# Biases by column-tiled row products turned on VectorE, the value bias folded in f32r passes, and buffers of its own for the first context, in a two-block cross-attention kernel

### What does this kernel compute?

```python
# x, ctx: [64, 128, 256] f32.  _ln: layer norm with gain and shift
# block 0: 16 heads of 64
qn, kn, vn = _ln(q, ln_q_g, ln_q_b), _ln(k, ln_k_g, ln_k_b), _ln(v, ln_v_g, ln_v_b)   # q = x, k = v = ctx
qh, kh, vh = (einsum('btd,hed->bhte', n, W) for n, W in ((qn, Wq), (kn, Wk), (vn, Wv)))
p = softmax((einsum('bhte,bhse->bhts', qh, kh) + rel_bias[idx]) / scale)
x = q + (p @ vh).transpose(0, 2, 1, 3).reshape(B, T, H * HS) @ fc_w.T + fc_b
h = _ln(x, ln2_g, ln2_b)
x = x + gelu(h @ W1.T + b1) @ W2.T + b2
# block 1: 16 query heads of 16, one key/value head, window mask
attn = softmax(mask((x @ Wq + bq) @ (ctx @ Wk + bk).T * s)) @ (ctx @ Wv + bv) @ Wo + bo
gate = silu(concat([attn, x]) @ Wg + bg)
out = attn * gate + x * (1 - gate)
x_hat = out * rsqrt(mean(out * out) + EPS) * rms_w
return x_hat - mean(x_hat, axis=1)
```

### Which lines change?

`bias_mm` multiplied each 128x128 block of a raw weight as the standing operand with one column, the shift. Now the shift, repeated over 32 columns, is the standing operand in each of four column tiles, and the raw weight moves; the bias comes out as rows, which VectorE turns with a 32x32 block transpose. `fold_bv` has its standing operand split into f32r parts in `hidS`, and does three passes in place of two f32 products. The first group's context has its statistics, tokens and raw data in buffers of its own (`first_*`, in `x1`), and is normalized on VectorE, not GpSimd. The order of calls and the banks for the start and groups 0 to 2 are new on all engines; the loop from group 3 is the same but for the waits of its first round. Diff, cut:

```diff
 def bias_mm(bank, slot, count, shift, n, *drains):
-    for c in range(NC_F):
-        last = pe.matmul(bank[:, c:c + 1], stage[slot][:, c * P:(c + 1) * P], shift[:, n:n + 1],
-                         start=(n == 0 and c == 0), stop=(n == KD - 1), skip_group_check=True)
+    by_block = stage[slot].rearrange("p (c j a) -> p j c a", j=NB, a=BLOCK)
+    for j in range(NB):
+        last = pe.matmul(bank[j * BLOCK:(j + 1) * BLOCK, 0:NC_F * BLOCK],
+                         shift[:, n:n + 1].broadcast_to([P, BLOCK]), by_block[:, j, :, :],
+                         start=(n == 0), stop=(n == KD - 1), skip_group_check=True)
...
 def fold_bv(bank, *drains):
     for c in range(NC_F):
-        for part in (HI, LO):
-            last = pe.matmul(bank[:, 0:D], bcol[:, c, :], f32(wfc[:, part, c, :]),
-                             start=(c == 0 and part == HI), stop=(c == NC_F - 1 and part == LO))
+        last = mm3(bank[:, 0:D], lambda part: bv_parts[:, part, c, :], lambda part: wfc[:, part, c, :],
+                   c == 0, c == NC_F - 1)
...
+turned_bias = gate[:, 0:NC_F * BLOCK:BLOCK]
+def turn_bias(bank, count):
+    till.wait_ge("bias_mm", count)
+    if count > KD:
+        till.wait_ge("bias", count // KD - 1 if count < 8 else 4)
+    dve.transpose(gate[:], bank[:, 0:NC_F * BLOCK]).then_inc(sem["bias_turned"], 1)
+    till.wait_ge("bias_turned", count // KD)
 def bias_out(dst, bank, count, scale):
-    till.wait_ge("bias_mm", count)
-    dve.tensor_scalar(dst[:], bank[:, 0:NC_F], scale, None, ALU.mult).then_inc(sem["bias"], 1)
+    turn_bias(bank, count)
+    dve.tensor_scalar(dst[:], turned_bias, scale, None, ALU.mult).then_inc(sem["bias"], 1)
 def spread_bv():
-    dve.tensor_copy(bcol, bv[:].unsqueeze(2).broadcast_to([P, NC_F, P])).then_inc(sem["bcol"], 1)
+    in_columns = bv[:].unsqueeze(2).broadcast_to([P, NC_F, P])
+    dve.tensor_copy(bv_parts[:, HI, :, :], in_columns).then_inc(sem["bv_hi"], 1)
+    till.wait_ge("bv_hi", 1)
+    dve.tensor_tensor(bv_parts[:, LO, :, :], in_columns, f32(bv_parts[:, HI, :, :]), ALU.subtract).then_inc(
+        sem["bcol"], 1)
+def first_c_less():          # first_c_norm (mult) and first_c_lo follow in the same manner
+    till.wait_ge("first_raw", 16)
+    till.wait_ge("first_in", 16)
+    dve.tensor_tensor(by_batch(normed[:]), by_batch(first_raw), by_token(0, stat_of), ALU.subtract)
...
 # SyncE
-cols_in()
 tokens_x(0)
+cols_in()
 weight_in(SOFT0, t["wq_t"][0:P, :])
 weight_in(SOFTT0, t["wq_t"][P:2 * P, :])
+tokens_c(0)
 weight_in(HID, t["wk_t"][0:P, :])
-out_x(0)
 weight_in(SOFTT1, t["wk_t"][P:2 * P, :])
 weight_in(SOFT1, t["wv_t"][0:P, :])
+consts_in()
+out_x(0)
+weight_in(SOFT0, t["wv_t"][P:2 * P, :], ("w_lo", 1), ("bias_mm", 1))
+out_c(0)
 in_x(0)
 raw_x(0)
-consts_in()
-weight_in(SOFT0, t["wv_t"][P:2 * P, :], ("w_lo", 1), ("bias_mm", 1))
+in_c(0)
+raw_c(0)
 weight_in(SOFTT0, half_of(t["fc_t"], 0), ("w_lo", 2), ("bias_mm", 2))
...
 # TensorE; before:
-bias_mm x6, proj_q(0, 0), proj_q_lo(0), bias_mm(banks[5], SOFTT1, 2, shifts[3], 0), fold_bv(banks[4]),
-proj_k(0, 0), proj_k_lo(0), kv_k(0), scores(0, 0), proj_k(0, 1), kv_v(0), proj_q(0, 1),
-bias_mm(banks[5], SOFT1, 2, shifts[3], 1), scores(0, 1), proj_q(0, 2), proj_k(0, 2), proj_v(0, 0), pv(0, 0)
+bias_mm x6, kv_k(0), proj_q(0, 0), proj_k(0, 0), proj_q_lo(0), proj_k_lo(0), kv_v(0), scores(0, 0),
+proj_q(0, 1), proj_k(0, 1), bias_mm(banks[0], SOFTT1, 2, shifts[3], 0), scores(0, 1),
+bias_mm(banks[0], SOFT1, 2, shifts[3], 1), proj_v(0, 0), proj_q(0, 2), fold_bv(banks[4]), proj_k(0, 2), pv(0, 0)
...
 # VectorE
 stats_x(0)
 moments_x(0)
+stats_c(0)
+moments_c(0)
+bias_out(bq, banks[5], 2, -SCALE0)
 var_x(0)
-flip_x(0)
 weight_lo_scaled(... wq[:, part, 0, :] ..., 1)
 weight_lo_scaled(... wq[:, part, 1, :] ..., 2)
 weight_lo_scaled(... wk[:, part, 0, :] ..., 3)
+scale_bq1()
+flip_x(0)
+bias_out(bk, banks[1], 4, 1.0)
 weight_lo_scaled(... wk[:, part, 1, :] ..., 4)
+var_c(0)
+flip_c(0)
+scale_rel()
 weight_lo_scaled(... wv[:, part, 0, :] ..., 5)
+bias_out(bv, banks[0], 6, 1.0)
 weight_lo_scaled(... wv[:, part, 1, :] ..., 6)
+spread_bv()
+first_c_less()
+first_c_norm()
+first_c_lo()
...
```

More of the change, by code:

```diff
@@ L289, in raw_x @@
                     return
-                if g >= 1:
+                if g == 1:
+                    till.wait_ge("x_lo", 1)
+                elif g >= 2:
                     till.wait_ge("c_less", g)
@@ L897, in tensor_program @@
[L897 to L907, removed]
@@ L918, in tensor_program @@
[L918 to L928, removed]
@@ L941, in tensor_program @@
[L941 to L957, removed]
-            mlp_in(0, 3, banks[4], ("k_out", 8))
-            proj_v(1, 2, banks[0], ("hid_out", 1))
-            mlp_out(0, 0, 0, banks[7], ("hid_out", 2))
-            mlp_out(0, 0, 1, banks[7])
-            scores(1, 3, (banks[2], banks[0]), (("q_out", 8),), (("v_out", 7),))
@@ L1007, in tensor_program @@
-            proj_q(2, 3, banks[1], ("min1", 8))
-            mlp_in(1, 0, banks[6], ("min0", 21))
-            proj_k(2, 3, banks[5], ("h_lo", 2))
-            mlp_in_lo(1, banks[6])
+            bias_mm(banks[5], SOFT0, 1, shifts[0], 0)
+            bias_mm(banks[5], SOFTT0, 1, shifts[0], 1)
+            bias_mm(banks[1], HID, 1, shifts[1], 0)
+            bias_mm(banks[1], SOFTT1, 1, shifts[1], 1)
+            bias_mm(banks[0], SOFT1, 1, shifts[2], 0)
+            bias_mm(banks[0], SOFT0, 2, shifts[2], 1)
@@ new lines, in tensor_program @@
+            kv_k(0, banks[6])
+            proj_q(0, 0, banks[3])
+            proj_k(0, 0, banks[2])
+            proj_q_lo(0, banks[3])
+            proj_k_lo(0, banks[2])
+            kv_v(0, banks[6])
+            scores(0, 0, (banks[7], banks[4]))
+            proj_q(0, 1, banks[5], ("bias", 1))
+            proj_k(0, 1, banks[1], ("bias", 2))
+            bias_mm(banks[0], SOFTT1, 2, shifts[3], 0, ("bias", 3))
+            scores(0, 1, (banks[2], banks[3]), (("k_out", 1),), (("q_out", 1),))
@@ new lines, in tensor_program @@
+            bias_mm(banks[0], SOFT1, 2, shifts[3], 1)
+            proj_v(0, 0, banks[7], ("min0", 1))
+            proj_q(0, 2, banks[5], ("q_out", 2))
+            fold_bv(banks[4], ("min0", 2))
+            proj_k(0, 2, banks[1], ("k_out", 2))
+            pv(0, 0, banks[2], ("min0", 3))
+            scores(0, 2, (banks[7], banks[3]), (("v_out", 1),), (("min0", 4),))
+            proj_q(0, 3, banks[5], ("q_out", 3))
+            proj_v(0, 1, banks[1], ("k_out", 3))
+            proj_k(0, 3, banks[7], ("min0", 5))
@@ new lines, in tensor_program @@
+            fc(0, 0, banks[3], ("min0", 6))
+            wo_wg(banks[5], 0, ("q_out", 4))
+            wo_wg(banks[5], 1)
+            pv(0, 1, banks[4], ("bias", 4))
+            fc_lo(0, 0, banks[3])
+            scores(0, 3, (banks[1], banks[2]), (("v_out", 2),), (("o_lo", 1),))
+            proj_v(0, 2, banks[7], ("k_out", 4))
+            proj_q(1, 0, banks[1], ("min0", 7))
+            fc(0, 1, banks[3])
+            kv_k(1, banks[7], ("v_out", 3))
+            pv(0, 2, banks[6], ("kv_turn", 1))
@@ new lines, in tensor_program @@
+            proj_v(0, 3, banks[2], ("min0", 8))
+            fc(0, 2, banks[3])
+            proj_k(1, 0, banks[4], ("o_lo", 2))
+            proj_q_lo(1, banks[1])
+            proj_k_lo(1, banks[4])
+            fold_bo(banks[5], ("w_lo", 14))
+            scores(1, 0, (banks[1], banks[2]), (("q_out", 5),), (("v_out", 4),))
+            proj_k(1, 1, banks[4], ("k_out", 5))
+            pv(0, 3, banks[1], ("min0", 9))
+            fc_lo(0, 1, banks[3])
+            proj_q(1, 1, banks[2], ("min0", 10))
@@ new lines, in tensor_program @@
+            proj_v(1, 0, banks[6], ("o_lo", 3))
+            scores(1, 1, (banks[4], banks[2]), (("k_out", 6),), (("q_out", 6),))
+            fc_lo(0, 2, banks[3])
+            proj_k(1, 2, banks[6], ("v_out", 5))
+            proj_q(1, 2, banks[4], ("min0", 11))
+            fc(0, 3, banks[3])
+            kv_v(1, banks[7])
+            fc_lo(0, 3, banks[3])
+            pv(1, 0, banks[2], ("min0", 12))
+            scores(1, 2, (banks[1], banks[0]), (("o_lo", 4),), (("bias", 5),))
+            proj_v(1, 1, banks[4], ("q_out", 7))
@@ new lines, in tensor_program @@
+            proj_q(1, 3, banks[6], ("k_out", 7))
+            proj_k(1, 3, banks[3], ("x1", 1))
+            turn_h(0, banks[1], ("min0", 13))
+            fc(1, 0, banks[0], ("min0", 14))
+            mlp_in(0, 0, banks[2], ("o_lo", 5))
+            mlp_in_lo(0, banks[2])
+            fc_lo(1, 0, banks[0])
+            mlp_in(0, 1, banks[1], ("h_lo", 1))
+            pv(1, 1, banks[3], ("k_out", 8))
+            mlp_in(0, 2, banks[4], ("v_out", 6))
+            proj_v(1, 2, banks[2], ("hid_out", 1))
@@ new lines, in tensor_program @@
+            mlp_in(0, 3, banks[6], ("q_out", 8))
+            mlp_out(0, 0, 0, banks[1], ("hid_out", 2))
+            mlp_out(0, 0, 1, banks[1])
+            scores(1, 3, (banks[5], banks[2]), (("bias", 6),), (("v_out", 7),))
```

(288 more changed lines are left out.)

447 lines of the change are left out of this document (209 added, 238 removed).

### What does the profiler show before the change?

The page is one execution under the profiler, slowest core; times in us unless marked ns, Lnnn a source line. Parts: engine busy times, 40 slices in busy tenths (PEclk is TensorE's granted clock), DMA queues, the critical chain, the costliest instruction groups (busy, mean ns, idle before and its releaser), DMA issues.

```text
span 1910.7 us, 55139 instructions
## 1 busy us (share of the span) xinstructions
PE 1864.4 (98%) x18732; PEld 1724.0 (90%) x18732; DVE 1513.2 (79%) x6779; ACT 1538.8 (81%) x5586; POOL 1295.8 (68%) x1330
## 2 busy tenths in 40 slices
PE   8999999999999999999999999999999999999984
PEld 8899999999999999999999999999999999999873
DVE  5667888888888888888888888888888888878864
ACT  3688888888888888888888888888888888888864
POOL 3547777667777767776767777766777776777654
PEclk9999999999999999999999999999999999999987
DMA  5533454454444444444444444444444444444332
GB/s 191 136 89 99 120 119 118 100 122 103 121 121 111 106 112 115 112 118 111 114 109 115 107 119 120 117 102 119 103 124 120 111 106 113 110 118 107 88 88 56
DMA packets 215274, 214.50 MB, mean 112 GB/s; under 512 B 29904, under 2 KB 197456, under 8 KB 214992
## 3 DMA queue, kind: packets, MB, share of 16 engines
q1 hardware_dynamic: 214992, 210.97, 44.4%
HBM read 67.23 MB, written 9.44 MB: 40 GB/s over the span
## 4 chain that ended last, share of the span: by engine, by line
PE 94%; DMA 1%; DVE 1%; ACT 1%; SPq 1%; issue 1%; POOL 1%; ACTq 0%; DVEq 0%; POOLq 0%
PE bank L539 11%; PE bank L540 11%; PE bank L541 11%; PE bank L557 8%; PE bank L553 8%; PE bank L554 8%; PE bank L710 7%; PE bank L723 7%; PE bank L545 4%; PE bank L835 4%; PE bank L848 3%; PE bank L546 3%; PE bank L549 3%; PE bank L563 2%; PE bank L611 2%; PE bank L571 1%
## 5 line engine op out<-in xcount | busy, mean ns | idle before, releaser
L2395 ACT ACTIVATE soft<-soft,row_min 128x128 f32<-128x128 f32 x1024 | 397.8, 394 | 17.1 <-DVE row_min L1524 16.8
L2473 ACT ACTIVATE soft<-soft,row_min 128x128 f32<-128x128 f32 x1024 | 397.5, 394 | 12.7 <-DVE row_min L1632 12.6
L225 DVE STREAM_TRANSPOSE turned<-soft 128x512 f32<-128x512 f32 x512 | 349.2, 692 | 10.8 <-POOL soft L2929 4.6
L2929 POOL TENSOR_TENSOR soft<-soft,inv_sum 128x512 f32<-128x512 f32 x256 | 267.4, 1046 | 130.2 <-DVE inv_sum L1532 125.6
L2938 POOL TENSOR_TENSOR soft<-soft,inv_sum 128x512 f32<-128x512 f32 x256 | 264.9, 1045 | 96.2 <-DVE inv_sum L1641 96.1
L1524 DVE CUSTOM_DVE_ANT_0 soft<-bank,relb 128x128 f32<-128x128 f32 x1024 | 231.7, 284 | 65.2 <-PE bank L710 64.8
L1632 DVE CUSTOM_DVE_ANT_0 soft<-bank,winb 128x128 f32<-128x128 f32 x1024 | 226.7, 285 | 16.0 <-PE bank L835 13.4
L2395 ACT ACTIVATION_READ_ACCUMULATOR soft<-soft,row_min 128x1 f32 x1024 | 196.7, 192 | 0.0
L2473 ACT ACTIVATION_READ_ACCUMULATOR soft<-soft,row_min 128x1 f32 x1024 | 195.8, 191 | 0.0
L1595 DVE TENSOR_TENSOR hidS<-hid,hidS 128x1024 fp32r<-128x1024 f32 x64 | 121.1, 1892 | 71.2 <-ACT hidS L2444 69.0
L710 PE MATMUL bank<-kT,qT 64*128 64x128 f32 x2048 | 148.7, 285 | 0.8 <-issue 0.4
(11 more groups left out here) (236 smaller groups left out, 6578.4 us busy)
## 6 DMA issues: line engine op xcount, KB each, us to landing
soft<-turned SPq DMA_DIRECT2D x1024, 128.0 KB, 2.8
tokens<-stats_by_row SPq DMA_DIRECT2D x64, 256.0 KB, 3.4
tokens<-in_x SPq DMA_DIRECT2D x32, 256.0 KB, 3.1
raw<-in_x_t SPq DMA_DIRECT2D x32, 256.0 KB, 2.8
tokens<-in_ctx SPq DMA_DIRECT2D x32, 256.0 KB, 2.8
raw<-in_ctx_t SPq DMA_DIRECT2D x32, 256.0 KB, 2.9
x<-in_x SPq DMA_DIRECT2D x32, 256.0 KB, 3.2
out<-gate SPq DMA_DIRECT2D x63, 128.0 KB, 3.2
```

Source lines behind the costliest of these rows:

```text
L225: return eng.transpose(turned[:, slot, :, s % 2, :, :].rearrange("p j h b -> p h j b"), soft[:, s, :, :].rearrange("p h (j a) -> p h j a", ...
L2395: last = act.activation(soft[:, s, h, :], soft[:, s, h, :], ACT.Exp, bias=row_min[:, s, h:h + 1], scale=-1.0, accum_out=row_sum[:, s, h:h ...
L2473: last = act.activation(soft[:, s, h, :], soft[:, s, h, :], ACT.Exp, bias=row_min[:, s, h:h + 1], scale=-1.0, accum_out=row_sum[:, s, h:h ...
L2929: pool.tensor_tensor(soft[:, m % NS0, :, :], soft[:, m % NS0, :, :], inv_sum[:, m % NS0, :].unsqueeze(2).broadcast_to([P, QUAD, SEQ]), ALU ...
```

### How long did it take before?

| | |
|---|---|
| median, lowest, highest | 1914.33, 1911.34, 1915.15 us |
| profiled execution | 1912.47 us, span 1910.7 us |
| TensorE matmul busy | 1864.4 us (98%) |
| TensorE weight load busy | 1724.0 us (90%) |
| ScalarE, VectorE, GpSimd busy | 1538.8 (81%), 1513.2 (79%), 1295.8 us (68%) |
| DMA | 214.50 MB, mean 112 GB/s |

### What was predicted before the run?

TensorE, 98% busy, bounds the kernel. First scores 11.7 us earlier, net 10.8 us after the work behind them, less about 1 us for lost filler, leaves 10 us off 1914.33 us: 1904.5 us, 8 in 10 between 1898 and 1911.

### Did it help?

The edit hardly moved the run time (-0.48%).

The changed kernel takes 1903.72 us (median of four runs, 1902.11 to 1905.46) against 1912.84 us for the kernel before (four runs, 1911.03 to 1915.15): a ratio of 0.9952, 95% interval 0.9935 to 0.9969, so 6 to 12 us faster. The 1914.33 us above, from which the forecast starts, is the median of three of these four runs. The two profiled executions differ by 7.0 us (spans 1910.7 and 1903.7 us).

A forecast was written before the change was run, and what follows sets the result against it.

The forecast's parts named there:

- TensorE's work falls by some 25 us, most of it not time: Start of the kernel: cheaper bias calls and value fold take some 25 us of work off TensorE, not all of it time.
- A bias call costs 0.72 us, up to twice that while the engine is slow: Bias calls on TensorE: 8 passes of 256 columns, 0.72 us against 3.43 us, twice that while the engine is slow.
- x and context land at 21 to 23 us, projections start near 26, scores near 32: Start: loads behind the value weights land at 21 to 23 us; projections near 26, first scores near 32, 11.7 us earlier.
- Behind the scores, fold and one more bias call cost a net 0.9 us: After first scores: fold adds 2.9 us, another bias call 0.7 us, the existing one shrinks by 2.7 us; net lead 10.8 us.
- Less filler behind the scores gives back about 1 us: Between first scores and first transposed softmax, 13.5 us apart before: less filler work loses about 1 us of the lead.
- The rival, late statistics that hold back the first projections until 40 us: Start: x and context statistics leave later, projections wait until 40 us, groups 0 to 2 stall 8 us; about 1920 us, slower 0.04.

### Why was the prediction right, and where its steps were off?

The main cause of the gain is the form of the bias products. With the column form put back alone in the changed kernel the time is 1911.53 us, a ratio of 0.9998 (0.9987 to 1.0009) to the kernel before, where the changed one has 0.9952 (0.9935 to 0.9969). The f32r fold and the own buffers with their new order, which that kernel keeps, gain nothing measurable as long as VectorE waits for column products ahead of the statistics. With those waits moved back they do gain with column products too, a ratio of 0.9980 (0.9970 to 0.9990).

- **Time, 1904.5 us forecast, 1903.72 us measured.** Inside the range of 1898 to 1911 us and in the forecast direction. The profiled executions show a lead of 7.0 us where the medians show 9.1 us; the forecast was 10. That the time came out within 0.8 us is in part luck: the forecast started from 1914.33 us, 1.5 us above the median of all four runs, and took off 3 us more than the traces show. Its steps, with the sizes measured below, give 9.4 - 1.7 - 1.2 = 6.5 us.
- **TensorE's work falls by some 25 us, most of it not time.** Right: 23.9 us less busy, 7.0 us less span. In the first 26 us its busy time went from 20.2 to 6.5 us and it waited for loads in place of that.
- **A bias call costs 0.72 us, up to twice that while the engine is slow.** Right: 1.08 us at the start and 0.57 us later, against 3.43 us in columns. Eight passes of 256 columns in 1.08 us are 0.135 us each, a quarter of the 0.51 us that each pass took in the full-width f32 products of the block-1 keys right after (2.05 us for four). The Trainium skill, "TensorEngine Tiling (Array Packing)", section "Tiling Modes", says that a 128x32 configuration has four tiles, which work independently; these passes agree with four at a time.
- **x and context land at 21 to 23 us, projections start near 26, scores near 32.** Too early. The raw x was there at 23.5 us and x ready for TensorE at 27.75 us, the context there at 26.4 us, after 5.8 us in the queues; TensorE stood 5.7 us for it. Ahead of the first projection stands also the product for the keys of block 1, which the sum left out: it started at 26.56 us, the projection at 28.04 us, so most of the lateness is x's own. First scores at 34.26 us against 43.67 us: 9.4 us earlier, where 11.7 us were forecast.
- **Behind the scores, fold and one more bias call cost a net 0.9 us.** Too small: TensorE's work between the first scores and the first product with the values grew by 1.7 us (12.1 to 13.8 us). The forecast let the bias call that already stood there shrink from 3.43 us, the price at the start. In the kernel before it took 1.84 us there, so it shrank by 1.3 us and not by 2.7 us.
- **Less filler behind the scores gives back about 1 us.** Right: the wait ahead of the first product with the values went from 1.00 to 2.06 us, and all idle time in that stretch grew by 1.2 us. The lead of 9.4 us at the scores was 6.5 us there.
- **The reason.** The prediction counted TensorE's passes as what the rows save, and named VectorE's order only as a risk. In the new order the runs show that order as the larger part. With column products VectorE waited 3.91 and 2.82 us for biases ahead of the statistics of x and context and 3.06 us ahead of the context's normalization, and the scores came at 40.13 us. With the same column products, but the biases read behind that normalization, they came at 34.40 us, and the ratio went from 0.9998 to 0.9980. With biases read late in both, columns and rows took 1908.12 and 1907.90 us. The traces of that pair stand 2.8 us apart at the first store, but the one with columns had TensorE at a granted clock of 0.50 from 43 to 49 us, which cost it about 2.7 us (an estimate from 25 passes at 0.21 in place of 0.12 us and a bias call of 2.31 in place of 1.88 us). So no run shows a saving of the rows by TensorE's own work in this order. Why rows read early (ratio 0.9952) are ahead of rows read late (0.9981) is shown only in part: seven of the 12 runs of the kernel with rows read late had a mean clock of 0.990 or less and took 1907.8 us or more, the five others 1906.2 us or less.
- **The parts are not additive.** Rows and f32r fold in the old order gave 1907.23 us, 5.0 us less than before: there the shared buffers held the context back until 36.7 us. Own buffers and new order with the old products gave 1917.57 us, 5.3 us more (3.2 us at a mean clock of 0.991 or more). Together they gave 9 us. The fold alone put back in f32 gave 1905.06 us: 4 us more work, of which about half fell into idle time, and a difference that the intervals do not separate.

The rival, late statistics that hold back the first projections until 40 us, with a slower kernel of about 1920 us, did not come: the projections started at 28.04 us, and even with the column products put back at 32.27 us (first scores at 40.13 us, and no gain in time).

### What carries over to other kernels?

When setup work is made cheap on one engine, look at who reads its result and where that read stands in the reader's program: an early read of something needed late holds back all that follows, here the statistics that release the first data. Here the products of a weight with a single vector were far cheaper with the vector repeated over 32 columns as standing operand in four column tiles and the weight moving (1.08 us against 3.43 us at the start, 0.57 us against 1.84 us later), the turn on VectorE costing 0.42 us. What that is worth in time depends on who waits for it. Reordering must go with its prices: the order that paid with cheap products took 3 to 5 us more than the old one with dear ones. And before a few microseconds between two traces are put down to the code, compare the pace of the same passes in both: one stretch of 6 us at the lower clock was as large as the effect looked for.

### What did the hardware show beside?

After the wait for the context the 256-column f32r passes of the first projections came 0.21 us apart, and from the second pass behind the scores 0.12 us apart. The chain of the changed kernel:

```profile
28.60 0.21 PE bank L582
...
38.13 0.12 PE bank L576
```

The column of the granted clock (the third from the end) prints 1.00 on both sides, as in the windows around the two rows

```profile
26.50:31.00 4.50, 4.44 (x17) 1.00 0.96 311
...
36.00:41.00 5.00, 4.51 (x53) 1.00 0.35 107
```

so the pace of the passes tells more there than that column. The Trainium skill, "TensorE: Matmul & The Clock Gate", section "Wait — 56ns, not 53.3ns?", gives N columns as N/1.2 GHz start to start at the lower clock and N/2.4 GHz plus 2.5 ns at the upper: 213 and 109 ns for 256 columns. The slower pace here is that of the lower clock, and the quicker one (0.12 us) a tenth above that of the upper.

With column products and the biases read late, the clock column does show it: 0.50 from 43 to 49 us with passes 0.21 us apart, and 1.00 again from 50 us with passes of 0.12 us. TensorE had no gap before that fall: it was busy for all 6.00 us from 36 to 42 us. With the same products and the biases read early, the profiled execution has 1.00 at the same place in its program. What decides it isn't shown.

VectorE's spread of the value bias, the same operation on the same data, took 0.69 us in the changed kernel, where GpSimd stood idle, and 1.75 us with the column products read early, where it ran beside GpSimd's normalization of x. With the column products read late, behind that normalization, it took 0.69 us again. VectorE in the kernel with 1.75 us:

```profile
28.14 1.75 DVE L1435 CAST hidS<-bv 128x1024 fp32r<-128x1024 f32 x1
```

and GpSimd:

```profile
27.83 1.52 POOL L3047 TENSOR_TENSOR raw<-raw,tokens 128x512 f32<-128x512 f32 x1 [5.57 <-DMA raw<-in_x_t]
```

The GpSimd operation had begun 0.31 us earlier, and the copy ended 0.54 us after it. The Trainium skill, "SBUF — State Buffer", section "SBUF: two separate sides", says that the two share a port pair as an exclusive lock, for the whole instruction of whichever starts first; on VectorE's side that holds for an operation in a two-port mode or with two SBUF inputs. If the copy is of that kind, the rows agree roughly: after the GpSimd operation it would need its 0.69 us, and it ended 0.54 us after it.
